# Query weights of a fused attention kernel: each 128-column stationary tile split into two of 64 columns

**Trace summary.** One profiled execution on the slowest core, in us unless ns is written; L12 is line 12 of the kernel. 1 busy time (PEld: TensorE's weight loads), 2 busy tenths in 40 slices (PEclk: granted clock), 3 DMA queues, 4 the chain that ended last, 5 costly groups with the idle time before them and its releaser, 6 DMA issues.

```text
span 821.5 us, 24195 instructions
## 1 busy us (share of the span) xinstructions
PE 803.2 (98%) x8552; PEld 760.6 (93%) x8552; DVE 667.3 (81%) x2509; ACT 522.1 (64%) x1612; POOL 466.3 (57%) x1245
## 2 busy tenths in 40 slices
PE   7999999999999999999999999999999999999988
PEld 5988999888889899999999999999999999999977
DVE  6898786888687888878788897878888878887875
ACT  5555454445645786775767677677766767677572
POOL 6823112203226776676757667666676756667653
PEclk9999999999999999999999999999999999999999
DMA  8510011000002223222232212223222232212210
GB/s 306 227 34 1 1 66 65 1 1 1 1 14 45 45 47 57 49 49 40 45 54 50 53 34 46 45 50 56 41 51 37 45 55 44 60 34 48 42 41 28
DMA packets 101338, 41.22 MB, mean 50 GB/s; under 512 B 91745, under 2 KB 98401, under 8 KB 100577
## 3 DMA queue, kind: packets, MB, share of 16 engines
q1 hardware_dynamic: 98896, 38.89, 20.4%
q10 hardware_dynamic: 2320, 0.79, 0.4%
HBM read 14.47 MB, written 4.19 MB: 23 GB/s over the span
## 4 chain that ended last, share of the span: by engine, by line
PE 89%; DVE 4%; issue 2%; ACT 2%; POOL 2%; DMA 1%; ACTq 0%; POOLq 0%; DVEq 0%
PE bank L492 59%; PE bank L684 17%; PE bank L706 9%; PE bank L556 1%; POOL par L1723 1%; PE bank L566 1%; PE bank L606 1%; PE bank L509 1%; DVE QA L1490 1%; DVE PT L1524 1%; ACT SM L973 1%; DVE SM L1502 1%; PE bank L580 0%; DMA QT<-QA 0%; PE bank L631 0%
## 5 line engine op out<-in xcount | busy, mean ns | idle before, releaser
L1884 POOL TENSOR_SCALAR SM<-SM,stb 128x32 f32<-128x32 f32 (+7 forms) x512 | 194.7, 398 | 100.2 <-DVE stb L1509 96.7
L973 ACT ACTIVATE SM<-SM,stb 128x32 f32<-128x32 f32 (+7 forms) x512 | 206.1, 404 | 61.7 <-DVE stb L1502 58.0
L684 PE MATMUL bank<-KT,QT 128*128 128x192 f32 (+7 forms) x1024 | 166.9, 306 | 5.0 <-DVE stb L1502 4.8
L684 PEld LDWEIGHTS bank<-KT,QT 128*128 128x128 f32 x1024 | 146.9, 190 | 9.2 <-DVE stb L1502 5.9
L1502 DVE CUSTOM_DVE_ANT_0 SM<-bank,CONST 128x32 f32<-128x32 f32 (+7 forms) x512 | 126.6, 298 | 35.2 <-PE bank L684 32.2
L492 PE MATMUL bank<-yh,wq_lo 128*128 128x256 f32 x512 | 148.2, 289 | 0.2 <-DVE QA L1490 0.2
L492 PE MATMUL bank<-yl,wq_hi 128*128 128x256 f32 x512 | 144.1, 281 | 0.0
L492 PE MATMUL bank<-yh,wq_hi 128*128 128x256 f32 x512 | 144.0, 281 | 0.0
L1524 DVE STREAM_TRANSPOSE PT<-SM 128x384 f32<-128x384 f32 (+3 forms) x256 | 115.6, 480 | 22.9 <-PE bank L706 22.9
L492 PEld LDWEIGHTS bank<-yh,wq_lo 128*128 128x128 f32 x512 | 96.6, 189 | 0.4 <-DVE QA L1490 0.4
L492 PEld LDWEIGHTS bank<-yl,wq_hi 128*128 128x128 f32 x512 | 96.6, 189 | 0.0
(11 more groups left out here) (207 smaller groups left out, 1986.1 us busy)
## 6 DMA issues: line engine op xcount, KB each, us to landing
QT<-QA SPq DMA_DIRECT2D x248, 64.0 KB, 2.2
C<-KV SPq DMA_DIRECT2D x256, 16.0 KB, 1.8
out<-fo SPq DMA_DIRECT2D x32, 128.0 KB, 2.0
X<-in_x SPq DMA_DIRECT2D x7, 512.0 KB, 10.9
stage<-in_wqn SPq DMA_DIRECT2D x2, 1024.0 KB, 9.6
stage<-in_wo SPq DMA_DIRECT2D x2, 1024.0 KB, 5.1
stage<-in_w1t SPq DMA_DIRECT2D x4, 256.0 KB, 5.3
stage<-in_w2t SPq DMA_DIRECT2D x2, 512.0 KB, 6.9
```

The costliest lines, as they stand in the source:

```text
L684: i = e.matmul(sbank[n % 2][:, at], Q[:, p, q, :, :].rearrange("p h c -> p (h c)"), KT[b % 3][:, p, 0:32 * q + 32], start=True, stop=True)
L973: i = e.activation(M[:, at], M[:, at], ACT.Exp, bias=S[:, 0, j:j + 1], scale=-1.0, accum_out=S[:, 1, j:j + 1])
L1884: i = e.tensor_scalar(P[:, at], P[:, at], S[:, 2, j:j + 1], 1.0, ALU.mult, ALU.mult)
```

**Old kernel.**

| what | value |
|---|---|
| time, median of 3 runs | 824.03 us (823.12 to 824.19) |
| span of the profiled execution | 821.5 us |
| TensorE matmuls busy (PE) | 803.2 us, 98% |
| TensorE weight loads busy (PEld) | 760.6 us, 93% |
| VectorE / ScalarE / GpSimd busy | 81% / 64% / 57% |
| chain of waits that ended last, share of PE | 89% |

**Computes.**

```python
q = (x @ Wq).reshape(B, S, N_HEADS, QK_DIM)             # Wq 256 x (16 * 192)
q_nope, q_rope = (q[..., :QK_NOPE], q[..., QK_NOPE:])   # 128 and 64
...
c_kv = c_kv * jax.lax.rsqrt(jnp.mean(c_kv * c_kv, axis=-1, keepdims=True) + RMS_EPS) * kv_norm_w
kv = (c_kv @ Wkv_b).reshape(B, S, N_HEADS, QK_NOPE + V_DIM)   # Wkv_b 64 x (16 * 256)
k_nope, v = (kv[..., :QK_NOPE], kv[..., QK_NOPE:])
...
scores = jnp.einsum('bqhd,bkhd->bhqk', q, k) * scale
```

**Change tried.** Each matmul of `w_nope` becomes two. One takes columns 0 to 63 of the stationary block and writes PSUM partitions 0 to 63; the other takes columns 64 to 127 and writes partitions 64 to 127. The moving operand, the sums, the bank, the semaphores and the place of the calls are the same.

```diff
                 for j in range(8):
-                    i = e.matmul(wbank[:, 64 * j:64 * j + 64], wn[:, j, 128 * k:128 * k + 128],
-                                 stk[:, g, 64 * j:64 * j + 64], start=True, stop=True)
+                    for half in range(2):
+                        at = 128 * k + 64 * half
+                        i = e.matmul(wbank[64 * half:64 * half + 64, 64 * j:64 * j + 64], wn[:, j, at:at + 64],
+                                     stk[:, g, 64 * j:64 * j + 64], start=True, stop=True)
                 i.then_inc(SEM["wn_t"], 1)
```

**Estimate beforehand.** TensorE was taken to bound the kernel where the change acts. Each call falls from 1.73 us to 0.87 + 0.30 = 1.17, four calls gain 2.2, so 824.0 - 2.2 = 821.8 us; predicted 821.9, range 820.9 to 825.3 us.

**Effect.** New time over old: 0.9978, so close to no change.

| what | before | after |
|---|---|---|
| time, median of 20 runs each | 823.18 us | 821.26 us |
| ratio after to before, 95% interval | | 0.9978 (0.9970 to 0.9986) |
| span of the profiled execution | 821.5 us | 819.0 us |
| matmuls of the trace | 8552 | 8616 |
| matmuls busy / weight loads busy | 803.2 / 760.6 us | 799.6 / 755.8 us |

The kernel is faster by 0.22%, or 1.8 us (0.0022 x 823.18), with an interval of 1.2 to 2.5 us. Two executions of the kernel after, of 879 and 1583 us, are disturbed ones that the ratio leaves out; the median in the table has all 20. There are 64 more matmuls in the trace and less busy time.

What follows compares the result with a forecast made beforehand.

Steps and rivals of the forecast that it cites:

- TensorE bounds this stretch and the time saved reaches the end: Around the four query-weight calls: TensorE waits for nothing, so nearly all of the 2.2 us gain should reach the end.
- The pace of a call before is that of its weight load and not of its 64 moving columns: Query-weight call before: 108 ns a record is the weight load's pace; 64 moving columns should stream in about 54 ns.
- The two halves load and multiply at once: Split query-weight matmuls: the halves of a pair load at once, as output-weight pairs started four loads within 0.08 us.
- A pair takes 54 ns: Split query-weight calls: a pair goes at about 54 ns, half of 108, so 16 pairs take 0.87 us a call.
- A change of shape costs 0.15 us on the way in and 0.15 on the way out: Switch of tile shape around each query-weight call: 0.15 us in and 0.15 out, 0.30 us a call against the gain.
- The sum: Per query-weight call 0.87 + 0.30 = 1.17 us, a gain of 0.56; four calls gain 2.2 us, giving 821.8 us.
- The chances: Whole kernel: 0.42 for faster by over 0.2%, 0.50 for within 0.2%, 0.08 for slower; likeliest gain 0.27%.
- The other side: Query-weight pairs stay at 108 ns or more, calls save nothing, switches add 1.2 us: 825.2 us; chance of slower 0.08.

**Why the prediction was right.**

- **TensorE bounds this stretch and the time saved reaches the end.** So it did. Between the transposes ahead of the first call and the second layer 2.02 us were saved, and 1.8 us (1.2 to 2.5) in the measured time. Three further kernels bear it out, with intervals of about 1 us either way for their times (from the ratios). All records of one half issued ahead of all of the other made the stretch 0.97 us longer than before and the kernel 0.9 us. The pairs issued twice over made it 1.70 us longer and the kernel 1.2. Wide and split heads in turn made it 2.93 us longer and the kernel 2.6.
- **The pace of a call before is that of its weight load and not of its 64 moving columns.** That was argued from a neighbour with 256 moving columns at 215 ns a record. It was shown with all records of one half issued ahead of all of the other: one record every 58 ns with 64 moving columns and a load of 64, where the kernel before has one every 112 ns with the same 64 moving columns and a load of 128. The Trainium skill, "TensorE: Matmul & The Clock Gate", in "LDWEIGHTS (loading the stationary operand)", has the load time as the number of stationary columns over 1.2, in ns. An estimate from that page is 107 ns for 128 columns and 53 for 64; the trace agrees with the halving, and both paces lie 5 ns over the estimate.
- **The two halves load and multiply at once.** This is the main cause of the measured gain. A call of 32 records took 1.08 us with the halves in pairs and 1.83 us with the same records in another order, against 1.73 us for the 16 wide ones. A pair comes every 58 ns, exactly the pace of a single record of one half, so the second half of a pair costs nothing more. For the loads this is shown: one behind the other they would take about 112 ns, as the load of 128 columns does. For the matmuls it is an estimate, as 64 moving columns were never timed by themselves: a quarter of 215 ns is 54 ns each, 108 for two in a row. The output weights, with 256 moving columns, show it outright, with eight records in 1.01 us where eight times 215 ns are 1.72. The Trainium skill, "TensorEngine Tiling (Array Packing)", in "Key Properties", says that different tiles can execute LdWeights and Matmul in parallel; the trace agrees for these two tiles.
- **A pair takes 54 ns.** This term was too small. A pair takes 58 to 59 ns (0.94 us for 16), so a call's work is 0.07 us over the 0.87 predicted. The 54 were half of 108, an average over 16 records in which the first two come close together; the steady pace before is 112 ns. The extra time is not a price of running side by side, as records of one half alone also come every 58 ns. Why a load of 64 columns takes 2 to 3 ns more than half of one of 128 stays open.
- **A change of shape costs 0.15 us on the way in and 0.15 on the way out.** Measured 0.14 (1.08 - 0.94) and 0.15 (the transposes at 0.59 against 0.44 us). With wide and split heads in turn, seven changes inside a call cost 0.14 us each. The Trainium skill, "TensorEngine Tiling (Array Packing)", in "Key Properties", says that a change of tiling mode drains TensorE, and sets it apart from a change of tile. The trace agrees that the mode is what is paid for: 16 pairs on two tiles pay once. No run here shows the drain itself.
- **The sum.** A call with both changes of shape: 1.17 us predicted, 1.08 + 0.15 = 1.23 measured. The gain of four calls: 2.2 us predicted, 2.0 in the trace and 1.8 in the times. The pair accounts for the difference to the trace. The predicted time started from 824.0 us, the median of 3 runs, while 20 runs of the kernel before have 823.18; so the time itself, 821.26, came out lower than the 821.9 predicted although the gain is smaller.
- **The chances.** The larger one, 0.50, was on a change within 0.2%. Measured are 0.22% with an interval of 0.14 to 0.30%, which lies across that bound: the runs do not decide between the two.
- **The other side.** Pairs that don't get under 108 ns would have made 825.2 us, 1.2 us over before. The kernel with the split kept and only the order changed comes close to that case, and it took 824.15 us, 0.9 over before.

Splitting each matmul gains 2.6 us inside the four calls (4 x 0.65), because two halves of 64 columns load in the time of one, and returns 0.6 us behind them (4 x 0.15) to the change back. Before, the four calls took 4 x 1.73 = 6.9 us together, so that this place could give little of the 823.

**What to carry to other kernels.**

In this kernel f32 matmuls with 64 moving columns and 128 fixed ones go at the pace of the load of the fixed ones, and two half-width tiles side by side nearly double it: from 112 ns for each full-width record to 58 for each pair. Put neighbours in program order in different halves, since all of one half and then all of the other gained nothing (1.83 us a call against 1.73 unsplit). Each run of such tiles pays about 0.3 us for entering and leaving the shape. An estimate from these figures: with some 50 ns gained a pair it takes six or seven pairs to break even, three or four f32 matmuls of the program, each of which is two records. No run here had so few. Put all of them together, and beside other work of the same shape if there is some; that last step was not tried.

**What was not expected of the hardware.**

With loads of 138 ns and matmuls of 222 ns in both traces, a call took 1.08 or 1.83 us by the order alone. Neither the length of a single record nor the sum of them told the pace; only the starts did. A second record on the other half came free: 58 ns for one record and 58 ns for two. When all of one half was followed by all of the other, TensorE still ran a few records side by side where the halves met, and saved three places of 58 ns. And a change of the shape costs about 0.14 us on the way to narrow and 0.15 on the way back, which is more than a whole full-width record of this size (0.11 us).
